# Two graph layers on eight cores: own tiles in natural order by whole-width transfers, and the turned rows' operand copied inside SBUF

**Profiler page.** One profiled execution on the slowest core, in us unless ns is written; L12 is line 12 of the kernel. 1 busy time (PEld: TensorE's weight loads), 2 busy tenths in 40 slices (PEclk: granted clock), 3 DMA queues, 4 the chain that ended last, 5 costly groups with the idle time before them and its releaser, 6 DMA issues.

```text
span 390.5 us, 3806 instructions; the slowest of 8 cores (374.9 to 390.5 us)
## 1 busy us (share of the span) xinstructions
PE 237.8 (61%) x1304; PEld 115.6 (30%) x1304; DVE 182.9 (47%) x383; ACT 78.1 (20%) x138; POOL 131.2 (34%) x156
## 2 busy tenths in 40 slices
PE   0072391306966687849627596966919693947950
PEld 0020130002532233415203332533606251714530
DVE  0221802255161773760346509398492790369134
ACT  0342444400240731512512033200000000000000
POOL 4000065140072264320135602158163375242011
PEclk9999578655998969959866967975968987768975
DMA  7999979999999999999999999999668189744000
GB/s 188 278 302 258 305 195 302 293 294 335 302 268 282 321 271 278 332 277 280 299 283 332 339 338 323 330 292 298 260 193 345 26 241 399 259 120 160 0 0 27
DMA packets 29738, 99.81 MB, mean 256 GB/s; under 512 B 4562, under 2 KB 4818, under 8 KB 29202
## 3 DMA queue, kind: packets, MB, share of 16 engines
q0 software_dynamic: 15936, 57.02, 45.1%
q1 hardware_dynamic: 7506, 23.62, 21.5%
q10 hardware_dynamic: 6272, 18.88, 17.8%
HBM read 99.24 MB, written 0.26 MB: 255 GB/s over the span
## 4 chain that ended last, share of the span: by engine, by line
DMA 38%; PE 25%; DVE 16%; issue 12%; POOL 4%; SPq 3%; POOLq 0%; ACT 0%; DVEq 0%
DMA gathered_rows<-adj_part,list_of_quarters 30%; PE acc_groups L400 20%; DVE turned_rows L619 10%; DMA own_chunks<-adj_own 7%; POOL gathered_rows L914 3%; PE acc_own L387 3%; SPq L322 1%; POOL powered L948 1%; SPq L329 1%; DVE in_tile L677 1%; PE end_z L431 1%; PE acc_layer L469 1%; DVE squares_and_eps L757 1%; PE z L448 0%; DVE rsum L749 0%
## 5 line engine op out<-in xcount | busy, mean ns | idle before, releaser
L914 POOL DMA_INDIRECT gathered_rows<-adj_part,list_of_quarters x96 | 91.8, 956 | 203.7 <-DVE turned_rows L619 105.9
L619 DVE STREAM_TRANSPOSE turned_rows<-gathered_rows 128x1024 f32<-128x1024 f32 x96 | 115.0, 1227 | 88.2 <-DMA gathered_rows<-adj_part,list_of_quarters 54.6
L400 PE MATMUL acc_groups<-turned_rows,rhs_layer 128*64 128x256 f32 x768 | 113.2, 440 | 43.4 <-issue 24.2
L387 PE MATMUL acc_own<-own_chunks,rhs_layer 128*64 128x512 f32 x256 | 79.0, 741 | 31.4 <-DVE rhs_layer L608 22.4
L400 PEld LDWEIGHTS acc_groups<-turned_rows,rhs_layer 128*64 128x64 f32 x768 | 66.0, 159 | 94.0 <-issue 50.6
L536 ACT ACTIVATE x_own<-own_chunks 128x1024 bf16<-128x1024 f32 x64 | 67.6, 1056 | 121.6 <-PE acc_own L387 68.7
L387 PEld LDWEIGHTS acc_own<-own_chunks,rhs_layer 128*64 128x64 f32 x256 | 22.4, 165 | 61.6 <-issue 48.9
L543 ACT ACTIVATE acc_sb<-acc_groups 128x256 f32<-128x256 f32 x6 | 2.3, 384 | 157.3 <-PE acc_groups L400 157.3
L457 PE MATMUL acc_layer<-adj_late,hd_listed 128*64 128x512 f32 x48 | 19.1, 913 | 16.7 <-DVE hd_listed L784 16.7
L418 PE MATMUL small<-in_list,in_tile 128*128 128x112 bf16 (+4 forms) x64 | 6.0, 225 | 32.9 <-DVE in_list L682 20.7
L948 POOL TENSOR_TENSOR powered<-to_power,minus_half 128x4 f32<-128x4 f32 (+1 forms) x8 | 10.1, 1267 | 32.9 <-DVE to_power L759 32.8
(11 more groups left out here) (100 smaller groups left out, 118.0 us busy)
## 6 DMA issues: line engine op xcount, KB each, us to landing
own_chunks<-adj_own SPq DMA_DIRECT2D x64, 256.0 KB
own_chunks<-adj_own ACTq DMA_DIRECT2D x64, 256.0 KB
own_chunks<-adj_own_own SPq DMA_DIRECT2D x4, 1024.0 KB
gathered_rows<-adj_part,list_of_quarters POOLq DMA_INDIRECT x96
turned_rows<-x_tiles SPq DMA_DIRECT2D x4, 256.0 KB, 15.1
turned_rows<-x_tiles ACTq DMA_DIRECT2D x4, 256.0 KB, 15.1
turned_rows<-u_tiles SPq DMA_DIRECT2D x4, 256.0 KB, 17.9
turned_rows<-u_tiles ACTq DMA_DIRECT2D x4, 256.0 KB, 17.8
```

The costliest lines, as they stand in the source:

```text
L387: last = nc.tensor.matmul(acc_own[half * D:(half + 1) * D, :], rhs0[:, t, :], own_tile(t)[:, half * HALF:(half + 1) * HALF], start=(t == 0 ...
L400: last = nc.tensor.matmul(acc_groups[g % 2][half * D:(half + 1) * D, 0:GROUP], rhs0[:, NB * e + i, :], turned[:, u % TURN_SLOTS, i, :], st ...
L619: nc.vector.transpose(turned[:, u % TURN_SLOTS, :, Q * q:Q * (q + 1)], ring[:, m % RING, :].rearrange("p (b j) -> p b j", j=Q)).then_inc(t ...
L914: nc.gpsimd.indirect_dma_start(out=ring[:, m % RING, :], out_offset=None, in_=rows, in_offset=bass.IndirectOffsetOnAxis(ap=idx_quarter[:, ...
```

**Starting point.**

| | before |
|---|---|
| median of 3 runs | 391.64 us (390.12 to 391.73) |
| profiled execution's own time | 392.4 us |
| its span, slowest core (core 1) | 390.5 us; the other cores 374.9 to 384.1 |
| PE busy | 237.8 us (61%) |
| DVE busy | 182.9 us (47%) |
| POOL / ACT busy | 131.2 / 78.1 us |
| moved by DMA | 99.81 MB, mean 256 GB/s |
| chain of waits, by engine | DMA 38%, PE 25%, DVE 16%, issue 12% |

**Task.**

```
x, adj: 8192 x 64, 8192 x 8192; u: 8192 x 64; W, b: 64 x 64, 64    # fp32
x  = layernorm(x + adj @ (x * (u >= 0.1) / 0.9))
h  = x @ W + b
a  = adj + eye;  degree = a.sum(1);  d = degree ** -0.5 (inf -> 0)
x  = layernorm(x + relu((d[:, None] * a * d[None, :]) @ h))
```

**Change tried.** The masked x is kept in natural order (`rhs0`), and the own tiles are loaded in natural order, one whole-width transfer of 128x1024 each, all on the SP queue, into a ring of 8 tiles. x and u come in four pieces of 8, 24, 16 and 16 tiles in place of two halves. The turned rows still need the order of runs, so `rhs0` is copied once into a second tensor, `rhs0_by_run`, by 32 transfers inside SBUF on the ACT queue. The own tiles of layer 1 are loaded after unit 11 of 12 instead of behind the own tiles. The list's blocks are 6, 10, 8, 14, 14, 12 tiles (before 8, 8, 12, 12, 16, 8), batches start at own tile 10 (before 13), folds and late products move to later batches, the late ring has 2 places instead of 4, and the last unit is multiplied in two parts of 128 columns.

```diff
-CHUNK = 2
-CHUNK_SLOTS = 5
-REFILL_BEHIND = 2
+OWN_SLOTS = 8
 RING = 11
 TURN_SLOTS = 2
-LATE_SLOTS = 4
+LATE_SLOTS = 2
+PIECES = [8, 24, 16, 16]
+PIECE_AFTER = {0: [1], 6: [2, 3]}
+MASK_AFTER = {1: [1], 9: [2], 11: [3]}
+QUARTERED_AFTER = {8: 0, 14: 1}
-LIST_BLOCKS = [8, 8, 12, 12, 16, 8]
+LIST_BLOCKS = [6, 10, 8, 14, 14, 12]
-FIRST_BATCH_AT = 13
-OWN_FINISH_AT = 66
+FIRST_BATCH_AT = 10
+FINISH_MIXED = (1, 4, 5, 6, 7)
+FINISH_ALONE = (4, 6, 7, 8, 14)
+OWN_FINISH_FROM = (60, 76)
...
     while m < batches:
         batch(m)
         m += 1
+        if m >= batches - BATCHES and (m - (batches - BATCHES)) % QUARTERS == 0 and m > batches - BATCHES:
+            plan.append(("part of unit", last_unit, (m - (batches - BATCHES)) // QUARTERS - 1))
+    own_late = [("late own", t) for t in range(own_tiles)]
+    plan += [("evict", last_group)] + own_late[:2] + [("fold", "group", last_group)] + own_late[2:own_tiles - 2]
+    plan += [("absorb", "group", last_group), ("powers", "group", last_group), ("normalise", "group", last_group)]
+    plan += [("late", last_group, s) for s in range(GROUP_TILES)] + own_late[own_tiles - 2:]
...
+        rhs0_by_run = sb("rhs_layer0_by_run", [P, KT, D])
+        own_ring = sb("own_ring", [P, OWN_SLOTS, OWN])
...
-        def load_chunk(engine, c, quarters):
-            e, b = divmod(c * CHUNK, NB)
-            for a in quarters:
-                engine.dma_start(chunks[Q * a:Q * (a + 1), c % CHUNK_SLOTS, :, :],
-                                 tiles_by_run[e, a, b:b + CHUNK, :, :].rearrange("b k r -> k b r")
-                                 ).then_inc(chunk_in[c % CHUNK_SLOTS], 16)
...
+            piece(0)
+            for t in range(KT):
+                load_own(t, adj_own[P * t:P * (t + 1), :])
+                for i in PIECE_AFTER.get(t, []):
+                    piece(i)
...
+            sp.wait_ge(unit_done, PARTS * SURE_GROUPS - 1)
+            for t in range(OT):
+                load_own(KT + t, adj_own_own[:, t, :])
...
+            def part_of_unit(u, s):
+                pe.wait_ge(transposed, BATCHES * u + QUARTERS * (s + 1))
+                products_of(u, slice(s * P, (s + 1) * P)).then_inc(unit_done, 1)
...
+            def quarter_part(e):
+                act.wait_ge(rhs0_made, PIECE_FROM.index(PER_PART * (e + 1)))
+                for a in range(QUARTERS):
+                    for r in range(QUARTERS):
+                        act.dma_start(rhs0_by_run[Q * a:Q * (a + 1), PER_PART * e + RUN * r:PER_PART * e + RUN * (r + 1), :],
+                                      rhs0[Q * r:Q * (r + 1), PER_PART * e + RUN * a:PER_PART * e + RUN * (a + 1), :]
+                                      ).then_inc(quartered[e], 16)
```

More of the change, by code:

```diff
@@ L52, in make_plan @@
     batches = BATCHES * PARTS * SURE_GROUPS
+    mixed = tiles - FIRST_BATCH_AT
     after_own, after_batch = defaultdict(list), defaultdict(list)
-    def batch_by(time):
-        return min(int((time - FIRST_BATCH_AT + 1) * RATE) - 1, batches - 1)
     def at_time(time, items):
@@ L63, in at_time @@
         else:
-            after_batch[batch_by(time)].extend(items)
+            after_batch[time - FIRST_BATCH_AT].extend(items)
     for i in range(len(LIST_BLOCKS)):
@@ L75, in make_plan @@
             at_time(LIST_FROM[i + 1] + n, step)
[L77 to L85, removed]
+    for own, pieces in MASK_AFTER.items():
+        after_own[own] += [("mask", i) for i in pieces]
+    for own, e in QUARTERED_AFTER.items():
+        after_own[own].append(("quarter", e))
+    after_batch[mixed].append(("evict own",))
+    for half, at in enumerate(OWN_FINISH_FROM):
+        after_batch[at].append(("fold", "own", half))
+        after_batch[at + 1] += [("absorb", "own", half), ("powers", "own", half)]
+        after_batch[at + 2].append(("normalise", "own", half))
     for g in range(SURE_GROUPS):
@@ L88, in make_plan @@
         for e in range(PARTS):
[L89 to L92, removed]
-        if g < SURE_GROUPS - 1:
[L94 to L97, removed]
-        else:
[L99 to L103, removed]
+            if (g, e) != (SURE_GROUPS - 1, PARTS - 1):
+                after_batch[last - BATCHES * (PARTS - 1 - e)].insert(0, ("unit", PARTS * g + e))
+        late_gathers = [("gather late", g, s) for s in range(GROUP_TILES)]
+        gather, fold, absorb, normalise, late = FINISH_MIXED if last < mixed else FINISH_ALONE
+        after_batch[max(last - RING, 0)].append(("gather x", g))
+        if g < SURE_GROUPS - 1:
+            after_batch[last + gather] += late_gathers
+            after_batch[last + fold] += [("evict", g), ("fold", "group", g)]
+            after_batch[last + absorb] += [("absorb", "group", g), ("powers", "group", g)]
+            after_batch[last + normalise].append(("normalise", "group", g))
+            for s in range(GROUP_TILES):
+                after_batch[min(last + late + s, batches - 2)].append(("late", g, s))
+        else:
+            after_batch[batches - 1] += late_gathers
+    plan = [("mask", 0)]
     def batch(m):
@@ L117, in make_plan @@
         plan += after_own[n]
-        if n == 4:
-            plan += [("mask", e) for e in range(1, PARTS)]
-        while m < (n + 1 - FIRST_BATCH_AT) * RATE:
+        if n >= FIRST_BATCH_AT:
             batch(m)
             m += 1
+    last_group, last_unit = SURE_GROUPS - 1, PARTS * SURE_GROUPS - 1
     while m < batches:
@@ L139, in two_layers_on_one_of_eight @@
     WIDTH = N // PARTS // QUARTERS
-    CHUNKS = KT // CHUNK
-    OWN_CHUNKS = OT // CHUNK
+    PIECE_FROM = [sum(PIECES[:i]) for i in range(len(PIECES) + 1)]
+    PER_PART = KT // PARTS
+    RUN = PER_PART // QUARTERS
     BLOCKS = len(LIST_BLOCKS)
@@ L179, in two_layers_on_one_of_eight @@
         late = sb("adj_late", [P, LATE_SLOTS, OWN])
-        staged = turned[:].rearrange("p u b j -> p (u b j)")[:, 0:2 * KT * D].rearrange("p (i n) -> p i n", i=2 * PARTS)
+        staged = turned[:, TURN_SLOTS - 1, :, :].rearrange("p b j -> p (b j)").rearrange("p (i t d) -> p i t d", i=2, d=D)
         x1_own = sb("x1_own", [P, OT, D])
@@ L258, in two_layers_on_one_of_eight @@
         end_z = [t[:, 0:OS * D].rearrange("p (s d) -> p s d", d=D) for t in end_banks]
-        x_in = [sem(f"x_in{e}") for e in range(PARTS)]
-        u_in = [sem(f"u_in{e}") for e in range(PARTS)]
-        chunk_in = [sem(f"chunk_in{i}") for i in range(CHUNK_SLOTS)]
+        x_in = [sem(f"x_in{i}") for i in range(len(PIECES))]
+        u_in = [sem(f"u_in{i}") for i in range(len(PIECES))]
+        quartered = [sem(f"quartered{e}") for e in range(PARTS)]
+        own_in = [sem(f"own_in{i}") for i in range(OWN_SLOTS)]
         gathered = [sem(f"gathered{i}") for i in range(RING)]
@@ L287, in own_tile @@
         def own_tile(t):
-            return chunks[:, t // CHUNK % CHUNK_SLOTS, t % CHUNK, :]
+            return own_ring[:, t % OWN_SLOTS, :]
         def own_tile_in(t):
-            c = t // CHUNK
-            return chunk_in[c % CHUNK_SLOTS], 16 * QUARTERS * (c // CHUNK_SLOTS + 1)
+            return own_in[t % OWN_SLOTS], 16 * (t // OWN_SLOTS + 1)
         def block_tiles(i):
@@ L337, in _ @@
         def _(sp):
[L338 to L353, removed]
@@ L355, in _, with piece @@
-            chunk(0)
-            piece(0)
[L357 to L368, removed]
+            def piece(i):
+                tiles = slice(PIECE_FROM[i], PIECE_FROM[i + 1])
+                sp.dma_start(staged[:, 0, tiles, :], u_tiles[:, tiles, :]).then_inc(u_in[i], 16)
+                sp.dma_start(staged[:, 1, tiles, :], x_tiles[:, tiles, :]).then_inc(x_in[i], 16)
@@ new lines, in load_own @@
+            def load_own(t, source):
+                if t >= OWN_SLOTS:
+                    sp.wait_ge(own_done, min(t - OWN_SLOTS + 1, KT))
+                    sp.wait_ge(sized, min(t - OWN_SLOTS + 1, KT))
+                sp.dma_start(own_tile(t), source).then_inc(own_in[t % OWN_SLOTS], 16)
+            piece(0)
+            for t in range(KT):
+                load_own(t, adj_own[P * t:P * (t + 1), :])
+                for i in PIECE_AFTER.get(t, []):
+                    piece(i)
+                if t == 2:
+                    sp.dma_start(not_own_sb[:], not_own).then_inc(not_own_in, 16)
+                    sp.dma_start(wb[0:D, :], w).then_inc(w_in, 16)
+                    sp.dma_start(wb[D:D + 1, :], b).then_inc(w_in, 16)
@@ L370, in _ @@
+            sp.wait_ge(sized, KT)
+            sp.dma_start(x1_own[:], x_own).then_inc(x_own_in, 16)
+            sp.wait_ge(unit_done, PARTS * SURE_GROUPS - 1)
+            for t in range(OT):
+                load_own(KT + t, adj_own_own[:, t, :])
             for part in range(2):
@@ L380, in own @@
             def own(t):
-                if t % NB == 0:
-                    pe.wait_ge(rhs0_made, t // NB + 1)
+                if t in PIECE_FROM:
+                    pe.wait_ge(rhs0_made, PIECE_FROM.index(t) + 1)
                 pe.wait_ge(*own_tile_in(t))
@@ L389, in own, with products_of @@
```

(93 more changed lines are left out.)

27 lines of the change are left out of this document (6 added, 21 removed).

**Predicted.** DMA engines bound the kernel to about 250 us, then turning and multiplying gathered rows; savings before 250 us carry through roughly one for one. Terms -11 - 13 + 7 - 3.5 - 5 + 5, about -21 us, give 371 us, between 353 and 387.

**Effect.** Run time went down by 3.6%.

| | before | after |
|---|---|---|
| median of 10 runs each | 391.55 us | 376.29 us (374.87 to 377.74) |
| ratio to before | 1 | 0.9641, 95% interval 0.9592 to 0.9689 |
| profiled execution, its span | 392.4 us, 390.5 us | 374.66 us, 372.9 us (core 3) |
| median span in the profiled execution, cores 0 to 3 / cores 4 to 7 | 381.0 / 376.9 us | 371.3 / 358.3 us |
| moved by DMA | 99.81 MB, mean 256 GB/s | 101.91 MB, mean 273 GB/s |

The kernel became 15.3 us faster; 20.6 us (391.6 to 371) had been forecast. One further execution of the kernel after took 395.4 us, with cores 0 and 1 late; such slow executions occur with either kernel and are not in the ratio.

What follows compares the result with a forecast made beforehand.

Steps and rivals of the forecast that it cites:

- The own tiles: Own-tile loads in the DMA-bound stretch: at the gathers' rate 33.5 MB need 103 us, not 121; 11 of 18 us counted saved.
- Layer 1's tiles: Layer 1's 4.2 MB of own tiles leave the full DMA stage for the nearly idle one: 13 us saved at 324 GB/s.
- +5 at the end: Layer 1's tiles and last late rows, 5.2 MB or 16 us, start only as the unit before last ends: 5 us charged.
- The copies: Copies inside SBUF add 2.1 MB to the full DMA stage: about 7 us lost.
- The start: First multiplication starts after a smaller piece and the gathers after six tiles: perhaps 5 us saved.
- the divided last unit: At the end, only half of the last unit's 7.13 us of products stays behind the last turned rows: 3.5 us saved.
- The strongest case for slower: Own tiles slow from eight-core shared memory: first term zero, early start only reorders, late loads cost 20 us; 402 us; slower 0.08.

**Why the prediction was right on the whole, and where its sum was not.**

**The main cause.** The gain comes from the width of the own tiles' transfers. Before, each pair of tiles came by four transfers of 32 neighbouring partitions, and the engines, all busy, moved 290 GB/s from 100 to 200 us; with transfers of all 128 partitions they move 330, and the mean 4 KB packet of these tiles takes 0.19 us in place of 0.24. The kernel before with only this changed, the tiles still in the order of runs out of a copy laid out so in memory, took 376.7 us, 4.3% less than the kernel before on the same chip (interval 3.1 to 5.5%); the whole change takes 376.3 us, 3.6% less (3.1 to 4.1%). With the bands put back into the kernel after, on one queue, it took 422.8 us; with four transfers of equal size whose 32 partitions (and rows read) lie 4 apart, 387.5 us. Between these two number, size and queue are the same, and the choice of 32 neighbouring partitions costs 35 us. The bands cost more in the new kernel than the change gained: with them on two queues it took 413.1 us, 22 us more than the kernel before. So the size of the cause is the one measured in the kernel before, and what makes bands dearer in the new kernel is only in part known (more transfers, a fuller ACT queue).

The Trainium skill, SBUF — State Buffer, section Door 1: The DMA port swizzle, says that DMA bandwidth depends on how many of SBUF's 16 ports the partitions of a transfer reach, and that partitions 0 to 31 reach only the 8 even ones. By that rule each of the four bands on one queue reaches half the ports, and partitions 4 apart reach all 16. These runs agree in direction, 282 against 327 GB/s from 100 to 200 us, gathers included. With the bands on two queues, two in each half of SBUF, the trace shows 290 GB/s. Which ports were busy no trace here shows, so that the ports are the reason is not shown.

**What bounds the kernel.** The prediction said that the DMA engines bound it to about 250 us, and that time saved there moves the rest forward one for one. That held in direction for the own tiles: they were done at 226 us on core 3 and 229 us on core 1, before at 254 us on core 1, and on core 5 the units of the later half started 21 to 30 us earlier than on the same core before. Not all of it arrived at the end, and the stage did not stay bound by the DMA engines up to 250 us once they had less to move: their share is 0.57 from 240 us on.

**The own tiles, forecast -11 us.** The mechanism was right and the term too small. The tiles' queues moved 277 GB/s of engine time against 324 on the gathers' queue, a saving of up to 18 us if the tiles ran like the gathers, and this was then cut to somewhat over half. They run at 335 GB/s, and the width alone measures 4.3% of the time, about 17 us.

**Layer 1's tiles, forecast -13 us, and +5 at the end.** This is the step that failed: moving layer 1's 4.2 MB behind the full stage was counted as 13 us saved, because their stage was full before. It saved nothing. With the tiles put back to the early place, the kernel after took 374.7 us, where a saving of 13 us less the 5 charged would have made it 384. The stage was full because of them: when the own tiles end, the gathers stand still behind their ring of 11, and POOL waits 9.4 us for turned rows while PE works on a unit of 9.9 us and DVE waits behind it for the last list block. On core 1 the DMA share of 240 to 270 us is 0.53 without the tiles and 0.84 with them, and the last unit comes no sooner without them. The charge of 5 us at the end was about right: from the last unit's products on the slowest core now takes 25.0 us in place of 20.7, and with the tiles at the early place the profiled spans were 3 to 4 us shorter.

**The copies, forecast +7 us.** Without them the kernel took 372.6 us; they cost 3 to 4 us, about half of their engine time of 7.1 us. That the other half is absorbed by the stage behind is an argument, not a measurement.

**The start and the divided last unit, forecast -5 and -3.5 us.** The division does what was said, 3.66 us of products behind the last turned rows for 7.13. The start gives nothing that can be measured: with the old list blocks and the batches from tile 13 on, the gathers began some 10 us later, and the kernel took 377.3 us, 1 us more, within a scatter of 371.4 to 391.1 us. The DMA share is 1.00 from 100 to 200 us in both, and on core 1 the own tiles were done at 229 us with either start.

**The sum.** An own-tile term that was 6 us too small and a copy term 3 us too large stood against a saving of 13 us that did not exist and a start worth about 1 us and not 5. So corrected, and with the 4.3 us seen at the end, the terms give some 13 us of gain; 15.3 were measured, and the 2 us between them are not explained (the terms come from different chips and scatter). That the forecast came within 5.3 us of the time is in part luck: the errors had opposite signs. The strongest case for slower, that the low rate lay in the memory shared by eight cores, is excluded: as many bytes go at 326 GB/s in the kernel before once the transfers are wide, and in the kernel after the same addresses in the same order go at 254 GB/s once they are bands.

**What is beside the width nets nothing.** The whole change and the width alone give 376.3 and 376.7 us, and by the ratios the width alone is no worse (0.9569 against 0.9641, with intervals that overlap). What natural order bought is wide transfers without a reordered copy in memory, and it paid 3 to 4 us of copies for it.

**A part of the gain is lost on four cores.** Cores 4 to 7 gained 376.9 - 358.3 = 18.6 us by their medians, cores 0 to 3 only 9.7, and the time is that of the slowest core. From the third to the fourth eviction of a group cores 0 to 3 now take 61 to 64 us and cores 4 to 7 52 to 53 us, where all eight took 50 to 51 us before; the last section shows the pause in that stretch, whose cause is open.

**What to carry to other kernels.**

When DMA engines are full, look at what a busy engine moves, queue by queue: MB over share of the span, against a queue beside it with packets of the same size. Here transfers into a band of 32 neighbouring partitions moved their packets slower (0.24 to 0.25 us for 4 KB) than transfers over all 128, or over 32 that lie 4 apart (0.19 us); if the data must lie in bands, permute it in memory or copy it once. A saving of bytes counts only if the stage stays full without them; look at what ends the gathers' waits there before taking the bytes off the sum.

**What the runs showed of the hardware that had not been expected.**

**Four cores that share a die pause on TensorE at the same places of the program.** The median spans of the kernel after:

```profile
die 0 (median of its cores): 371.3 us, clock 0.781
die 1 (median of its cores): 358.3 us, clock 0.783
```

The mean granted clock is the same. In the timelines of core 3 and then of core 5, both of the kernel after (PE's unit of products, ACT's eviction behind it, PE's next step):

```profile
286.14 0.38 ACT L539 ACTIVATE acc_sb<-acc_groups 128x256 f32<-128x256 f32 x1 [54.83 <-remote]
...
267.70 9.91 PE L377 MATMUL acc_groups<-turned_rows,rhs_layer_by_run 128*64 128x256 f32 x64 [6.69 <-DVE turned_rows L597]
286.67 1.08 PE L444 MATMUL z<-fold,acc_sb 128*128 128x65 f32 x4 [9.06 <-ACT acc_sb L539]
```

```profile
275.33 0.38 ACT L539 ACTIVATE acc_sb<-acc_groups 128x256 f32<-128x256 f32 x1 [44.82 <-PE acc_groups L377]
...
266.11 9.16 PE L377 MATMUL acc_groups<-turned_rows,rhs_layer_by_run 128*64 128x256 f32 x64 [6.68 <-DVE turned_rows L597]
275.86 0.63 PE L444 MATMUL z<-fold,acc_sb 128*128 128x65 f32 x4 [0.58 <-ACT acc_sb L539]
```

On core 5 the eviction follows the last product at once. On core 3 the 64 products are on record by 277.6 us, and the increment of the semaphore that the eviction waits for comes 8.9 us after the last of them started. It is so on all four cores of that die (8.2 to 9.7 us), again two units later (5.6 to 6.8 us), and on none of the other four. In the kernel before the tenth unit has gaps among its products, 9.8 to 11.4 us in sum on cores 0 to 3 and none on cores 4 to 7. On another chip, in the kernel before with wide transfers, it was cores 4 to 7 that had them (9.9 to 10.9 us). The profile calls the releaser "remote" and shows nothing to explain it; the granted clock is recorded at 0.5 or 1.0 on both dies. It was not tried further, and stays open.

**A queue's issue shows when transfers get small.** With own tiles in transfers of 128 KB, 4 partitions apart, SP took 0.76 us for each of 69 in a row, where it takes 0.33 us (median, 100 to 200 us) for a whole tile of 512 KB in the kernel after. The kernel lost 11 us, although the DMA engines still moved 327 GB/s from 100 to 200 us.
